# Delta's bias as a weight row, a fourth stashed block per chunk, and wider residual additions in a Mamba and MoE kernel

### What is the reference?

```python
u, res = split(x @ W_in);  u = silu(causal_conv3(u, W_conv))
dt, Bm, Cm = split(u @ W_x)                    # 16, 16 and 16 columns
delta = softplus(dt @ W_dt + b_dt)
h = exp(delta * A) * h + (delta * u) * Bm      # over time, for each of 16 states
y = sum_n(h * Cm);  y = (y + u * D_param) * silu(res)
x1 = layernorm(x + y @ W_out)
out = layernorm(x1 + experts(x1))              # top 2 of 8, capacity 1280
```

### What does the change do?

It has three parts. First, `b_dt` is loaded as row 64 of `w_dt`, and row 64 of `xdT` is set to 1, so that the product dt @ W_dt already holds the bias, and the Abs and Relu of ScalarE (and one operation on VectorE ahead of chunk 0) take none. Second, the stash gets one more state: block 1 of state 13 goes over ScalarE into the buffer `row1` in each of the chunks 0 to 13; chunk 14 gets states 13 and 14, chunk 15 stays as it was. The transposed sum C1 then takes five parts in place of four (in chunk 15, which closes chunk 14, five in place of three), the last of them in slot 12. Third, the residual additions handle two token blocks, 512 columns, in one instruction, and the counts of `rows_summed` follow.

```diff
-STASH = {c: {5: "extra", 6: "gap", 14: "row0"} for c in range(TOK // CL)}
-STASH[CHUNKS - 2] = {5: "w0", 6: "w1"}
+STASH = {c: {5: "extra", 6: "gap", 13: "row1", 14: "row0"} for c in range(TOK // CL)}
+STASH[CHUNKS - 2] = {5: "w0", 6: "w1", 13: "w2", 14: "w3"}
...
+BIAS_ROW = 64
...
-            pe.wait_ge(rows_summed, self.c * LT - (LB if same[k - 1] == "o0" else 0))
+            pe.wait_ge(rows_summed, self.c * 2 - (1 if same[k - 1] == "o0" else 0))
...
-                             (b_dt[:], a["b_dt"]),
+                             (w_dt[BIAS_ROW:BIAS_ROW + 1, :], a["b_dt"]),
...
+            pool.wait_ge(consts_set, N_PADS)
+            nc.gpsimd.memset(xdT[BIAS_ROW:BIAS_ROW + 1, :], 1.0).then_inc(row_set, 1)
+            pool.wait_ge(row_set, 1)
...
-                nc.scalar.activation(tmp[:, t, :], lead_bank[f"d{t}"][:], ACT.Abs, bias=b_dt[:, t:t + 1]
-                                     ).then_inc(lead_abs, 1)
+                nc.scalar.activation(tmp[:, t, :], lead_bank[f"d{t}"][:], ACT.Abs).then_inc(lead_abs, 1)
...
-                    nc.scalar.activation(tmp[:, j, :], bank[:], ACT.Abs, bias=b_dt[:, j:j + 1])
-                    last = nc.scalar.activation(delta[other][:, j, :], bank[:], ACT.Relu, bias=b_dt[:, j:j + 1])
+                    nc.scalar.activation(tmp[:, j, :], bank[:], ACT.Abs)
+                    last = nc.scalar.activation(delta[other][:, j, :], bank[:], ACT.Relu)
...
-                    nc.vector.tensor_scalar(delta[0][:, t, :], lead_bank[f"d{t}"][:], b_dt[:, t:t + 1], 0.0, ALU.add,
-                                            ALU.max).then_inc(lead_relu, 1)
+                    nc.vector.tensor_scalar(delta[0][:, t, :], lead_bank[f"d{t}"][:], 0.0, None, ALU.max
+                                            ).then_inc(lead_relu, 1)
...
-                for l in O_BLOCKS[int(name[1])]:
-                    nc.vector.tensor_tensor(resid[:, l, :], gen_bank[s.fill_at[name][0]][:, l % 2 * DM:(l % 2 + 1) * DM],
-                                            x_rows[:, l, :], ALU.add).then_inc(rows_summed, 1)
+                first = O_BLOCKS[int(name[1])][0]
+                nc.vector.tensor_tensor(resid[:, first:first + 2, :], gen_bank[s.fill_at[name][0]][:].rearrange(
+                    "p (l d) -> p l d", l=2), x_rows[:, first:first + 2, :], ALU.add).then_inc(rows_summed, 1)
...
             lead_ud(0)
+            pe.wait_ge(row_set, 1)
             pe.wait_ge(lead_copied, 1)
```

More of the change, by code:

```diff
@@ L259, in attention @@
         w_rt = sb("w_rt", [P, KD, NE])
-        b_dt = sb("b_dt", [P, DT])
         d_par = sb("d_par", [P, DT])
@@ L327, in attention @@
         lead_u = sem("lead_u")
+        row_set = sem("row_set")
         lead_copied = sem("lead_copied")
@@ L699, in lead_size @@
                 act.wait_ge(ring_full, LEAD.index(f"d{t}") + 1)
-                nc.scalar.activation(tmp[:, t, :], lead_bank[f"d{t}"][:], ACT.Abs, bias=b_dt[:, t:t + 1]
-                                     ).then_inc(lead_abs, 1)
+                nc.scalar.activation(tmp[:, t, :], lead_bank[f"d{t}"][:], ACT.Abs).then_inc(lead_abs, 1)
                 if t in RELU_ON_ACT:
-                    nc.scalar.activation(delta[0][:, t, :], lead_bank[f"d{t}"][:], ACT.Relu, bias=b_dt[:, t:t + 1]
-                                         ).then_inc(lead_relu, 1)
+                    nc.scalar.activation(delta[0][:, t, :], lead_bank[f"d{t}"][:], ACT.Relu).then_inc(lead_relu, 1)
             def lead_soft(t):
@@ L1001, in sum_rows @@
                 wait_over(dve, x1_ready, c * LT - LT)
-                for l in O_BLOCKS[int(name[1])]:
-                    nc.vector.tensor_tensor(resid[:, l, :], gen_bank[s.fill_at[name][0]][:, l % 2 * DM:(l % 2 + 1) * DM],
-                                            x_rows[:, l, :], ALU.add).then_inc(rows_summed, 1)
+                first = O_BLOCKS[int(name[1])][0]
+                nc.vector.tensor_tensor(resid[:, first:first + 2, :], gen_bank[s.fill_at[name][0]][:].rearrange(
+                    "p (l d) -> p l d", l=2), x_rows[:, first:first + 2, :], ALU.add).then_inc(rows_summed, 1)
             def measure_rows(s, name):
-                dve.wait_ge(rows_summed, s.c * LT - (LB if name == "o0" else 0))
+                dve.wait_ge(rows_summed, s.c * 2 - (1 if name == "o0" else 0))
                 for l in O_BLOCKS[int(name[1])]:
@@ L1248, in gather_stash @@
                 if m == 0:
-                    pe.wait_ge(rows_summed, c * LT)
+                    pe.wait_ge(rows_summed, c * 2)
                 pe.wait_ge(stashed, stashed_until(c, names[m]))
@@ L1391, in finish @@
                 pe.wait_ge(summed, sums_until(c - 1, NST - 1, 1))
-                pe.wait_ge(rows_summed, (c - 1) * LT)
+                pe.wait_ge(rows_summed, (c - 1) * 2)
                 close_rows(1)
@@ L2558 @@
         "W_conv": g["W_conv"].reshape(DT, P, N_TAPS).transpose(1, 0, 2), "W_convT": g["W_conv"].T, "W_x": g["W_x"],
-        "W_dt": g["W_dt"], "b_dt": g["b_dt"].reshape(DT, P).T, "D_param": g["D_param"].reshape(DT, P).T,
+        "W_dt": g["W_dt"], "b_dt": g["b_dt"].reshape(1, DI), "D_param": g["D_param"].reshape(DT, P).T,
         "A_log": g["A_log"], "W_out": g["W_out"], "router_wT": g["router_w"].T,
```

### Where does the old version spend its time?

The page is one execution under the profiler, slowest core; times in us unless marked ns, Lnnn a source line. Parts: engine busy times, 40 slices in busy tenths (PEclk is TensorE's granted clock), DMA queues, the critical chain, the costliest instruction groups (busy, mean ns, idle before and its releaser), DMA issues. The chain is left out here.

```text
span 2388.5 us, 39557 instructions
## 1 busy us (share of the span) xinstructions
PE 2252.5 (94%) x14205; PEld 1817.8 (76%) x14205; DVE 2146.2 (90%) x2917; ACT 1744.9 (73%) x2931; POOL 1854.8 (78%) x1032
## 2 busy tenths in 40 slices
PE   9999999999999999999999998746999999999996
PEld 5677777777777777777777766645999999999995
DVE  6999999999999999999999999986787787787785
ACT  6989989999899999998998998842344334444445
POOL 5899999999999999999999999953336436436466
PEclk9999999999999999999999999976999999999998
DMA  3122222222122222221222211112122322322353
GB/s 114 63 63 72 72 81 71 72 71 81 62 72 72 80 72 72 71 81 62 72 72 80 72 63 63 62 71 75 32 67 45 85 67 45 87 65 45 88 193 144
DMA packets 88722, 178.93 MB, mean 75 GB/s; under 512 B 9152, under 2 KB 51904, under 8 KB 88528
## 3 DMA queue, kind: packets, MB, share of 16 engines
q1 hardware_dynamic: 73648, 154.11, 19.4%
q0 software_dynamic: 14880, 22.29, 5.2%
HBM read 140.20 MB, written 36.18 MB: 74 GB/s over the span
## 5 line engine op out<-in xcount | busy, mean ns | idle before, releaser
L1105 DVE TENSOR_TENSOR_SCAN hst<-da,dbu 128x512 f32<-128x512 f32 x1008 | 1173.5, 1209 | 16.1 <-ACT da L806 10.5
L612 POOL TENSOR_TENSOR dbu<-du,b_all 128x2048 f32<-128x2048 f32 x254 | 1154.5, 4547 | 22.3 <-DVE hst L1105 22.3
L806 ACT ACTIVATE da<-delta,a_neg 128x512 f32<-128x512 f32 x1008 | 694.2, 697 | 99.4 <-DVE hst L1105 94.0
L2464 PE MATMUL gu<-x_part,w_part 128*128 128x384 f32 (+1 forms) x2304 | 484.0, 359 | 2.1 <-DVE silu L2285 1.4
L2464 PEld LDWEIGHTS gu<-x_part,w_part 128*128 128x128 f32 x2304 | 401.5, 188 | 32.9 <-issue 3.4
L1272 PEld LDWEIGHTS hd<-ident,hst 128*128 128x128 f32 x2040 | 241.6, 142 | 183.0 <-issue 121.0
L772 ACT ACTIVATE hTC<-w,c_tok 128x512 f32<-128x512 f32 x510 | 349.8, 686 | 18.0 <-PE w L1272 12.7
L1190 PE MATMUL gen<-xT,w_u 128*128 128x512 f32 x720 | 360.8, 596 | 0.1
L1272 PEld LDWEIGHTS w<-ident,hst 128*128 128x128 f32 x2040 | 244.6, 141 | 141.7 <-issue 96.7
L1272 PE MATMUL hd<-ident,hst 128*128 128x128 f32 x2040 | 314.0, 277 | 33.1 <-DVE yacc L991 25.3
L991 DVE SCALAR_TENSOR_TENSOR yacc<-hd,c_tok,yacc 128x512 f32<-128x512 f32 x457 | 334.9, 733 | 11.1 <-PE hd L1272 6.1
(11 more groups left out here) (350 smaller groups left out, 2842.4 us busy)
## 6 DMA issues: line engine op xcount, KB each, us to landing
b_all<-b_rows SPq DMA_DIRECT2D x128, 512.0 KB, 3.6
xT<-in_xT SPq DMA_DIRECT2D x16, 514.0 KB, 5.1
xT_r<-in_xT SPq DMA_DIRECT2D x16, 512.0 KB, 5.0
x_rows<-in_x SPq DMA_DIRECT2D x16, 512.0 KB, 3.8
w_raw<-in_wg SPq DMA_DIRECT2D x8, 1024.0 KB, 5.0
w_raw<-in_wu SPq DMA_DIRECT2D x8, 1024.0 KB, 7.2
w_raw<-in_wd SPq DMA_DIRECT2D x8, 1024.0 KB, 9.6
x_dram<-x SPq DMA_DIRECT2D x15, 512.0 KB, 3.0
```

The costliest lines, as they stand in the source:

```text
L612: nc.gpsimd.tensor_tensor(dbu[DBU[n]][:], du[parity][:], b_n, ALU.mult).then_inc(dbu_ready, 1)
L806: nc.scalar.activation(da_bank[t % 2][:], delta[parity][:, t, :], ACT.Exp, scale=a_neg[:, t, n:n + 1]).then_inc(da_ready, 1)
L1105: nc.vector.tensor_tensor_scan(hst[DBU[n]][:, t, :], decay[:], dbu[DBU[n]][:, t, :], 0.0, ALU.mult, ALU.add).then_inc(scanned, 1)
L2464: last = nc.tensor.matmul(gu_bank[n % 2][i][:, 0:width(n)], gu_part[wp][:, i, kk, f * P:(f + 1) * P], x_part[xp][:, kk, tokens_of(j)], sta ...
```

### What were the times without the change?

| | before |
|---|---|
| time, median of 3 (lowest to highest) | 2389.99 us (2388.69 to 2390.75) |
| span of the profiled execution | 2388.5 us |
| TensorE busy | 2252.5 us (94%) |
| VectorE busy | 2146.2 us (90%) |
| GpSimd busy | 1854.8 us (78%) |
| ScalarE busy | 1744.9 us (73%) |

### What was predicted before the run?

VectorE was taken to bound the scan stage: 11.7 us of dropped additions plus 4.5 us from wide residual additions, about 16 us, two thirds of it (10.5 us) reaching the end. Predicted 2379.5 us, range 2372 to 2389.

### What happened to the run time?

The edit cost 2.0% of the run time.

The changed kernel takes 2436.57 us (median, 2435.62 to 2438.75) against 2390.26 us, a ratio of 1.0197 with a 95% interval of 1.0184 to 1.0209: 46 us slower, where 10.5 us faster was forecast.

A forecast was written before the change was run, and what follows sets the result against it.

The forecast's parts named there:

- VectorE sets the pace: Scan stage: VectorE, busy 98.61 of 100 us, sets the pace, against 95.73 for GpSimd and 90.94 for ScalarE.
- two thirds of the 16 us taken from it reach the end: Scan stage: of about 16 us of VectorE time removed, about two thirds, 10.5 us, shorten the kernel.
- The 11.7 us that the block was to save: Chunks 0 to 14: 16 VectorE additions of 0.73 us dropped by the larger stash, 11.7 us.
- TensorE's added transposes, 0.15 us each, eat part of the gain: Scan stage: 64 added transposes, 10 us on TensorE, 0.6 us a chunk, eat the gain as TensorE has little slack.
- the late C1 product may hold up ScalarE and the scans, by 0.6 us a chunk: Scan stage, full TensorE: added transposes and C1 ending two slots later cost 0.6 us a chunk, 2399 us; slower 0.12.
- Abs and Relu without a per-partition bias save 0.8 us of ScalarE a chunk: ScalarE, scan stage: eight at 0.58 instead of 0.69 us may save 0.8 us a chunk, as much as the new copy costs.
- the wide residual additions save 0.3 us a chunk: VectorE, scan stage: four additions of 0.41 us become two of about 0.68, saving 0.3 us a chunk, 4.5 us in all.

### Why was the prediction wrong?

The cause of the 46 us is the slot of one small product. The fourth stashed block adds a fifth part to the transposed sum C1, which TensorE builds in PSUM and ScalarE copies out at the start of the next chunk, and the slot table puts it in slot 12, where the last part had been in slot 10. ScalarE reads C1 in its slot 12, but TensorE runs about two slots behind: its slot 10 waits for a copy that ScalarE makes in slot 12. So ScalarE stood still for 2.6 us a chunk, the decay of slot 13 stood behind the read in its queue, and VectorE's scan waited 2.4 us for it. Two runs show it from both sides: the kernel before with only its last part of C1 moved to slot 12, no work added, took 2436.3 us; the changed kernel with the fifth part in slot 10, all its work kept, took 2393.4 us. With the product left late and the read moved to slot 14 it took 2390.1 us.

- That VectorE sets the pace, and that two thirds of the 16 us taken from it reach the end. Wrong. VectorE was busy 98.6 of 100 us, but a share is an average. The dropped addition made its slot 0.64 us shorter, and two slots later the scans took 0.65 us longer, part waiting for TensorE's transposes and 0.40 us for GpSimd, which makes three operations of 4.55 us in a row before state 15. The 12 slots up to there last 18.4 us with the dropped addition and without it. With the fourth block taken out again, and only the bias row and the wide additions left, the kernel took 2386.6 us; with the block and with the stop removed, 2390.1 us (read in slot 14) or 2393.4 us (part in slot 10). The 11.7 us that the block was to save brought nothing, and it cost 3.5 to 6.8 us.
- That TensorE's added transposes, 0.15 us each, eat part of the gain. Right as a mechanism, though there was no gain to eat. With the added part in slot 10 the time from the scan of slot 11 to the next grew by 0.44 us, which is four transposes at 0.109 us from the start of one to the next in the trace, and the chunk by as much against the kernel without the fourth block.
- That the late C1 product may hold up ScalarE and the scans, by 0.6 us a chunk, the way that was given for a slower kernel. The right place, the wrong size and cause; the sum behind the forecast had nothing for it. It was priced as added work of a full TensorE; it is a wait in a cycle of three queues, 2.5 us in slot 12 and, with what follows, 3.35 us a chunk of 95.64 us. The prediction read that the product ended two slots later and did not compare this with the slot in which it is read, nor look up in the timeline how far TensorE runs behind ScalarE.
- What comes after the stop, which the prediction did not have: another 1.1 us a chunk in states 4 and 5, of which 0.2 us comes back by slot 27. TensorE stood still for 1.93 us (until 449.53 us in the timeline), and about a microsecond after it began again the granted clock fell from 1.00 to the lower of its two levels, 1.2 GHz of 2.4, for some 3.4 us by the shares 0.64 and 0.51 of the two stretches below; four transposes that took 0.60 us took 1.06. Here is the granted clock of the changed kernel (figure after the last bracket):

```profile
448.00:450.00 2.00, 0.47 (x4) 0.48 (x5) 1.10 (x1) 2.00 (x4) 2.00 (x2) 1.00 0.00 0
450.00:452.00 2.00, 1.79 (x12) 1.56 (x11) 2.00 (x4) 1.90 (x5) 2.00 (x1) 0.64 0.03 8
452.00:454.00 2.00, 2.00 (x10) 1.91 (x9) 2.00 (x2) 1.82 (x4) 2.00 (x2) 0.51 0.19 70
```

  It fell so in 13 chunks, 2 to 14. Chunk 1 had the same stop (ScalarE 2.62 us, TensorE 1.93 us, the scan 2.43 us), but there the clock stayed at 1.00:

```profile
152.00:154.00 2.00, 0.35 (x3) 0.36 (x4) 0.98 (x1) 2.00 (x4) 2.00 (x2) 1.00 0.00 0
154.00:156.00 2.00, 1.77 (x14) 1.30 (x13) 2.00 (x4) 1.90 (x4) 2.00 (x1) 1.00 0.00 0
156.00:158.00 2.00, 2.00 (x14) 1.85 (x13) 2.00 (x3) 1.96 (x4) 1.92 (x3) 1.00 0.00 0
```

  In chunk 1 it took 13.72 us from the scan of slot 16 to that of slot 24, as in the kernel without the fourth block (13.72), and in chunk 3, with the clock low, 14.81; the whole chunk took 97.89 against 98.77 us. So the 1.1 us are the clock's and not the backlog of the stop, and by my estimate some 11 of the 46 us are (0.88 us in 13 chunks). The Trainium skill ("TensorE: Matmul & The Clock Gate", section "HAM oscillation — how this bites in real kernels") describes this pattern for a kernel that waits for DMA, a wait between bursts after which the next burst starts cold. The trace agrees, after a stop of 1.93 us, in 13 of the 15 chunks that have the stop.
- That Abs and Relu without a per-partition bias save 0.8 us of ScalarE a chunk. The size was right: 689 to 598 ns and 698 to 607 ns, eight of them 0.73 us. The Trainium skill ("ScalarE: Activation LUTs", section "What ACT_TABLE_LOAD costs") gives about 93 ns for each such operand, and the measured 91 ns agree. Little of it reached the end, as VectorE seldom waited for ScalarE: in the kernel before for 0.07 and 0.04 us, at the scans of slots 43 and 48, and with the bias row and the wide additions alone these two waits are gone and slots 42 to 47 are 0.15 us shorter.
- That the wide residual additions save 0.3 us a chunk. The durations agree, 4 x 0.414 against 2 x 0.676 us. In the slots of these additions 0.14 us went, and in slot 26 0.13 us came back. Together with the bias row, 3.0 us of the kernel was gained, of it 0.13 us in each of the chunks 3 to 12; no run took the two apart.

The way to the right answer was in the trace of before:

```profile
433.45 0.60 PE L1222 MATMUL gen<-ident,resid 128*128 128x128 f32 x4
...
435.27 0.59 ACT L757 ACTIVATE yT<-gen 128x512 f32<-128x512 f32 x1
...
437.35 0.60 PE L1272 MATMUL hd<-ident,hst 128*128 128x128 f32 x4
```

ScalarE read C1 at 435.27 us, 1.2 us after TensorE's last part of it, from slot 10, had ended at 434.05 us, and TensorE came to its slot 12 (the last line) only at 437.35 us. A part put there could not be in time.

### What carries over to other kernels?

In a schedule laid out by hand over several in-order queues, the slot numbers of two engines are not the same instant: when a product moves or gets one more part, compare its new end with the instruction that reads it, by the gap between the two queues in the timeline, and move the reader with it. Removing work from the engine with the highest busy share pays only up to the next wait that ends elsewhere; follow the saving forward to that wait before counting it. If a change adds work at a boundary and loses far more than that work costs, run the old kernel with only the order changed: that separates the two in one run.

### What did the runs show of the hardware?

- After a stop of TensorE of 1.93 us the granted clock fell to its lower level for some 3.4 us (0.64 and 0.51 in two stretches of 2 us) in 13 of 15 chunks of the changed kernel, whose mean clock in the scan stage was 0.98 against 1.00. In chunk 1, with the same stop and the clock at 1.00, the chunk was 0.88 us shorter than in chunk 3 (97.89 against 98.77 us): a short stall of TensorE can cost more than its length, by what the clock takes after it.
- On VectorE a 512-column addition lasts 733 ns, but one more between two scans lengthens the row by only 0.64 us (1.76 against 1.11 us from scan to scan): neighbouring instructions overlap by some 0.09 us. A sum of mean durations overstates what dropping an instruction saves.
